# Splitting the first pair's terms, the output products and the last norm of a four-layer attention stack, with a new written order in layers 1 to 3

## The chip, the cores and the metric

The kernel runs on the 8 cores of one Trainium2 chip, each with its own part of the batch and no exchange between them. The metric is the device time of one execution, in microseconds (us), of the slowest core.

## The reference, cut to what matters

Four cross-attention layers follow each other on x of shape (16, 128, 256), all with the same context ctx of that shape. Each core has two batch elements.

```python
# layer 0: 16 heads of 64; features on axis 1 (128), length 256; weights of the two halves of the length differ
h = concat_i(Wqkv_i @ x[:, :, half_i] + Winj_i @ ctx[:, :, half_i])      # i = 0, 1
q, k, v = split(h);  p = softmax((q + r_w_bias) @ k * 64**-0.5);  x = norm(Wo @ (p @ v) + bo + x)
# layer 1: latents x attend to [ctx, x], 16 heads of 16, then RMS norm and an MLP (gelu, 1024 wide)
a = softmax(mask(q @ k / 16)) @ v @ out_w + out_b + x;  x = mlp(rmsnorm(a) * postnorm_w) + x
# layer 2: norm, 16 heads of 16 over ctx, then norm and an MLP
h = attention(ln(x), ctx) @ cproj_w + cproj_b + x;      x = h + mlp(ln(h))
# layer 3: 32 query heads of 8 over 8 key heads, then a norm
y = attention(x, ctx) @ Wo + bo + x
out = (y - mean(y)) * rsqrt(var(y) + eps) * gamma + beta
```

## The kernel before, in words

Everything is written out by hand: each engine has one list of steps, runs them in that order, and waits on semaphores. A step is a small function such as `scores(layer, b, u)`, where b is the batch element (0 or 1) and u a unit of heads.

**Layer 0** works through 8 pairs of heads. For each pair m the queries `q0_m` and keys `k0_m` are sums over s = 0 (x) and s = 1 (context) of three products of split numbers: each operand is a rounded part (`w_hi`, `z_hi`, made by ScalarE) and a remainder (`w_lo`, `z_lo`, made by VectorE; from pair 1 on GpSimd makes `w_lo`). `piece0("q", m)` and `piece0("k", m)` are 12 products each, two halves c of the length times two sources s times three terms; `piece0_v` makes the values from unsplit operands. For pair 0 the weights come in three transfers (`load_first(0..2)`: the queries' blocks, the keys', the values'), between them x and the context. Then follow scores (L456), row maximum (VectorE), exponential (ScalarE), normalizing (GpSimd), transposes (L478), values (L489) and the output product summed over all heads (`out0`, L511) into `acc_0` and `acc_1`, one per batch element.

**Layers 1 to 3** share steps: `scores` (TensorE), `scaled` and `row_max` (VectorE, L1140 and L1148), `exps` (ScalarE, L1599), in layer 1 `recips` (VectorE) and `normalize1` (GpSimd, L1802), in layers 2 and 3 instead `invert_sums` (L1155) after the values, `turn` (transposes, L577) with `copy_turned` (ScalarE, L1607), `values`, `copy_o` (VectorE, into `att`), `out_product` (L606), `add_attention` and `attention_moments` (VectorE), `inverse` (GpSimd: variance plus eps, L1810, and its power -1/2, L1813), a norm, and in layers 1 and 2 the MLP: `turn_norm`, `inner` (L680), `gelus`, `outer` (L689). `copy_v3`, `copy_k3`, `spread_k2` and `spread_k3` prepare the keys and values of layers 2 and 3, which depend on the context alone, and stand wherever the list has them; `values_in3` is the product for layer 3's values.

Small results go through three PSUM banks. The table `USES` gives each result its bank and its turn there: the next result in a bank waits until the one before has been copied. So the order of TensorE's list and the table belong together.

Of the kernel before, what the change touches and what calls it, by code (L numbers as in the profile page):

```python
# [14 lines left out]
P = 128  # L15
# [6 lines left out]
CH = 2  # L22
# [56 lines left out]
def bank_uses(order):  # L79

    count, out = [0, 0, 0], {}
    for name, bank in order:
# [15 lines left out]


def xattn_stack(nc, x, ctx_in, ctx_t, mask1, mask2, mask3, w0, wo0_t, wa1, wm1, wa2, wm2, wa3,  # L100
                cols, rows, ident_in, out):
    with ExitStack() as ctx:
# [126 lines left out]
        z_loaded = [sem(f"z_loaded{k}") for k in range(SRC)]  # L229
# [100 lines left out]
        def _(sp):  # L330
# [56 lines left out]
        def _(pe):  # L387
# [19 lines left out]

            def piece0(what, m):

                dst, k = begin(f"{what}0_{m}").rearrange("p (b l) -> p b l", b=B), m % 2  # L410
                sel = 0 if what == "q" else 1
                if m == 0:
                    pe.wait_ge(w_first_split, sel + 1)
                else:
                    pe.wait_ge(w_split, m)
                for c in range(CH):
                    at = slice(c * P, (c + 1) * P)
                    terms = [(w, z, s) for s in range(SRC) for w, z in ((w_hi, z_hi), (w_lo, z_hi), (w_hi, z_lo))]
                    for t, (w, z, s) in enumerate(terms):
                        if m == 0 and t % 3 == 0:  # L420
                            if s == 1 and c == 0 and what == "q":
                                stay_awake(LEN)
                            pe.wait_ge(z_split, s + 1)
                        mm = pe.matmul(dst[:, :, at], w[:, k, (sel * CH + c) * SRC + s, :], z[:, s, :, at],  # L424
                                       start=t == 0, stop=t == len(terms) - 1)
                end(f"{what}0_{m}", mm)

# [92 lines left out]
            piece0("q", 0)  # L520
            piece0("k", 0)
# [272 lines left out]
            pe.wait_ge(wo0_loaded, 16)  # L794
            scores0(TAIL + 2)
            values0(TAIL - 2)
            pe.wait_ge(wa1_loaded, 16)
            values0(TAIL - 1)
            pe.wait_ge(wa2_loaded, 16)
            pe.wait_ge(wa3_loaded, 16)  # L800
            scores0(TAIL + 3)
            start_sum(1)
            turn0(TAIL)
            start_sum(0)
            pe.wait_ge(ctx_loaded, 16 * B)
            turn0(TAIL + 1)
            out0(4, 5, 0)
            pe.wait_ge(pads_set, 3)
            out0(0, 1, 0)
            values0(TAIL)  # L810
            values0(TAIL + 1)
            out0(1, 2, 0)
            out0(6, 7, 0)
            turn0(TAIL + 2)
            out0(5, 6, 0)
            pe.wait_ge(ones_set, 4)
            pe.wait_ge(exp_done, N0)
# [12 lines left out]
            out0(2, 3, 1)  # L830
            out0(7, PAIRS, 1)
            k1(0)
            q1(0)
            q1(1)
            scores(1, 0, 0)
            keys2()
            scores(1, 0, 1)
            v1(1)
            scores(1, 0, 2)
            k1(1)  # L840
            scores(1, 0, 3)
            turn(1, 0, 0, (1,))
            turn(1, 0, 0, (0,))
            v1(0)
            scores(1, 1, 0)
            pe.wait_ge(wm1_loaded, 16)
            turn(1, 0, 1, (0,))
            turn(1, 0, 1, (1,))
            x1(1)
# [6 lines left out]
            values_in3()  # L856
            keys3()
            turn(1, 0, 3, (0,))
            turn(1, 0, 3, (1,))
            scores(1, 1, 3)  # L860
            values(1, 0, 3)
            turn(1, 1, 0, (1,))
            turn(1, 1, 0, (0,))
            out_product(1, 0)
            pe.wait_ge(wm2_loaded, 16)
            turn(1, 1, 1, (1,))
            turn(1, 1, 1, (0,))
# [6 lines left out]
            turn(1, 1, 3, (1,))  # L874
            values(1, 1, 3)
            inner(1, 0, 0)
# [6 lines left out]
            inner(1, 1, 1)  # L883
            l2in(0)
            outer(1, 1, 0)
# [10 lines left out]
            turn(2, 0, 1, (0,))  # L896
            turn(2, 0, 1, (1,))
            scores(2, 1, 1)
# [14 lines left out]
            outer(2, 0, 1)  # L913
            inner(2, 1, 0)
            l3in(0)
# [5 lines left out]
            outer(2, 1, 1)  # L921
            turn(3, 0, 0, (0,))
            scores(3, 0, 2)
            l3in(1)
            turn(3, 0, 1, (0,))
            turn(3, 0, 0, (1,))
            q3(1)
            turn(3, 0, 1, (1,))
            scores(3, 0, 3)
            values(3, 0, 0)  # L930
            turn(3, 0, 2, (0,))
            scores(3, 1, 0)
            values(3, 0, 1)
            turn(3, 0, 2, (1,))
            turn(3, 0, 3, (0,))
            scores(3, 1, 1)
            turn(3, 0, 3, (1,))
            values(3, 0, 2)
            turn(3, 1, 0, (0,))
            scores(3, 1, 2)  # L940
            turn(3, 1, 0, (1,))
            values(3, 0, 3)
            scores(3, 1, 3)
            turn(3, 1, 1, (0,))
            turn(3, 1, 1, (1,))
            out_product(3, 0)
            values(3, 1, 0)
            turn(3, 1, 2, (1,))
            turn(3, 1, 2, (0,))
            values(3, 1, 1)  # L950
            turn(3, 1, 3, (1,))
            turn(3, 1, 3, (0,))
# [6 lines left out]
        def _(dve):  # L959
# [69 lines left out]
            def split_z(s):  # L1029
                dve.wait_ge(z_hi_ready, s + 1)  # L1030
                nc.vector.tensor_tensor(z_lo[:, s], z_raw[:, s], z_hi[:, s].bitcast(F32), ALU.subtract).then_inc(z_split, 1)  # L1031
# [9 lines left out]
            for s in range(SRC):  # L1041
                split_z(s)
                split_first(s)
# [270 lines left out]


            row_max0(TAIL + 2)
            dve.wait_ge(row_loaded, 16)
            row_max0(TAIL + 3)
            copy_pt(TAIL)
            copy_pt(TAIL + 1)  # L1320
# [175 lines left out]
        def _(act):  # L1496
# [61 lines left out]
            for s in range(SRC):  # L1558
                round_z(s)
                round_first(s)  # L1560
# [439 lines left out]
```

## Time and profile before

| | |
|---|---|
| median of three runs | 237.37 us (236.62 to 237.71) |
| the profiled execution: time, span of its slowest core (core 5) | 237.79 us, 236.0 us |
| spans of the eight cores | 233.3 to 236.0 us |
| TensorE matmul busy (core 5) | 215.7 us, 91% |
| ScalarE, VectorE, GpSimd busy | 147.8, 146.4, 88.8 us |

The span is from a core's first instruction to its last; the time has 1.8 us around it. A group of rows says who was idle, for how long, and what ended the wait.

### The profile page before, as it was taken

How to read it: one execution, taken by the hardware profiler on the slowest of the kernel's cores; microseconds unless marked ns; L12 is line 12 of the kernel's file. 1: busy time of each engine (PE TensorE's matmuls, PEld its weight loads, DVE VectorE, ACT ScalarE, POOL GpSimd, SP SyncE). 2: the span in 40 equal slices, each digit the busy share in tenths (PEclk: the TensorE clock that was granted, in tenths of full speed). 3: DMA queues.
4: the chain of work that ended last, by engine and by line, in shares of the span. 5: the costliest groups of instructions: out<-in, count | busy, mean ns of one | idle time of the engine just before them, and what ended most of it. 6: DMA issues, size and time to landing. Idle time of an engine off the chain costs nothing.

```text
span 236.0 us, 5118 instructions; the slowest of 8 cores (233.3 to 236.0 us)
## 1 busy us (share of the span) xinstructions
PE 215.7 (91%) x1996; PEld 172.2 (73%) x1996; DVE 146.4 (62%) x299; ACT 147.8 (63%) x440; POOL 88.8 (38%) x90
## 2 busy tenths in 40 slices
PE   7598999999999999999999989978898989989861
PEld 3488979898898978887778878964567976645650
DVE  2257675565747551347898964347995508798863
ACT  4348687787694755223899974234795248999920
POOL 7047469484573516031669873212012400200101
PEclk9999999999999999999999999997999999999995
DMA  5646876866300000019910000000000000000001
GB/s 139 233 145 184 190 175 212 303 197 193 115 0 3 0 4 0 3 44 312 294 64 0 4 0 3 0 1 3 0 3 0 3 0 0 3 0 6 3 0 44
DMA packets 4696, 17.00 MB, mean 72 GB/s; under 512 B 704, under 2 KB 2496, under 8 KB 4032
## 3 DMA queue, kind: packets, MB, share of 16 engines
q1 hardware_dynamic: 4672, 16.68, 23.6%
q8 instruction: 16, 0.26, 0.4%
q14 instruction: 8, 0.07, 0.1%
HBM read 16.41 MB, written 0.26 MB: 71 GB/s over the span
## 4 chain that ended last, share of the span: by engine, by line
PE 71%; DVE 14%; ACT 6%; DMA 3%; issue 2%; POOL 2%; SPq 0%; POOLq 0%; DVEq 0%; ACTq 0%
PE ps_w L424 7%; PE ps_t L489 6%; PE ps_w L436 6%; PE ps_t L478 6%; PE ps_s L456 5%; PE ps_t L577 4%; PE ps_w L680 4%; PE ps_s L628 4%; PE ps_w L511 3%; PE ps_s L689 3%; PE ps_s L762 3%; DMA z_raw<-ctx_dram 3%; ACT probs L1599 3%; DVE probs L1140 3%; PE ps_w L689 2%
## 5 line engine op out<-in xcount | busy, mean ns | idle before, releaser
L1599 ACT ACTIVATE probs<-probs,negmax 128x128 f32<-128x128 f32 (+1 forms) x128 | 45.8, 420 | 9.6 <-DVE negmax L1148 9.5
L1795 POOL TENSOR_TENSOR probs<-probs,rsum 128x1024 f32<-128x1024 f32 (+1 forms) x16 | 29.4, 1842 | 32.2 <-DVE rsum L1005 29.7
L1544 ACT ACTIVATE probs<-ps_s,negmax 128x256 f32<-128x256 f32 x64 | 29.8, 481 | 11.2 <-DVE negmax L1000 8.5
L1148 DVE TENSOR_REDUCE negmax<-probs 128x4 f32<-128x512 f32 (+1 forms) x40 | 26.2, 673 | 0.2
L1607 ACT COPY pt<-ps_t 128x512 f32<-128x512 f32 x40 | 21.9, 580 | 4.0 <-PE ps_t L577 3.7
L577 PE MATMUL ps_t<-ident,probs 128*128 128x128 f32 x160 | 22.9, 280 | 1.5 <-ACT probs L1599 1.5
L577 PEld LDWEIGHTS ps_t<-ident,probs 128*128 128x128 f32 x160 | 17.4, 140 | 8.0 <-ACT probs L1599 4.8
L424 PE MATMUL ps_w<-z_hi,w_hi 128*128 128x256 f32 x64 | 19.0, 297 | 2.7 <-DVE z_lo L1031 2.7
L1785 POOL TENSOR_TENSOR w_lo<-w_raw,w_hi 128x1024 fp32r<-128x1024 f32 x7 | 16.6, 2375 | 11.5 <-ACT w_hi L1523 11.5
L1810 POOL TENSOR_SCALAR var_eps<-mv 128x1 f32<-128x1 f32 (+1 forms) x10 | 2.2, 221 | 48.2 <-DVE mv L1099 43.3
L1802 POOL TENSOR_TENSOR probs<-probs,rsum 128x512 f32<-128x512 f32 x16 | 16.4, 1040 | 10.2 <-DVE rsum L1176 10.2
L1000 DVE TENSOR_REDUCE negmax<-ps_s 128x4 f32<-128x1024 f32 x15 | 17.8, 1217 | 3.2 <-PE ps_s L456 3.2
L1140 DVE SCALAR_TENSOR_TENSOR probs<-ps_s,mask_t 128x512 f32<-128x512 f32 x24 | 15.9, 685 | 3.6 <-PE ps_s L628 2.7
L424 PE MATMUL ps_w<-z_hi,w_lo 128*128 128x256 f32 x64 | 18.1, 283 | 0.0
L424 PE MATMUL ps_w<-z_lo,w_hi 128*128 128x256 f32 x64 | 18.1, 283 | 0.0
L436 PE MATMUL ps_w<-w_raw,z_raw 128*128 128x128 f32 x128 | 16.7, 281 | 1.2 <-DVE q_lo L976 0.9
L436 PEld LDWEIGHTS ps_w<-w_raw,z_raw 128*128 128x128 f32 x128 | 15.3, 191 | 2.2 <-DVE q_lo L976 1.6
L478 PE MATMUL ps_t<-ident,probs 128*128 128x128 f32 x128 | 16.6, 273 | 0.0
L424 PEld LDWEIGHTS ps_w<-z_hi,w_hi 128*128 128x128 f32 x64 | 12.2, 190 | 6.0 <-DVE z_lo L1031 3.1
L1027 DVE COPY pt<-ps_t 128x512 f32<-128x512 f32 x16 | 11.0, 686 | 8.0 <-PE ps_t L478 8.0
L489 PE MATMUL ps_t<-pt,v 128*64 128x256 f32 x128 | 15.8, 386 | 0.0
L1552 ACT COPY pt<-ps_t 128x512 f32<-128x512 f32 x16 | 9.5, 592 | 9.7 <-PE ps_t L478 9.7
(156 smaller groups left out, 489.4 us busy)
## 6 DMA issues: line engine op xcount, KB each, us to landing
w_raw<-w_dram SPq DMA_DIRECT2D x7, 768.0 KB, 6.6
m_w<-wm_dram SPq DMA_DIRECT2D x2, 2048.0 KB, 13.4
a_w<-wa_dram SPq DMA_DIRECT2D x2, 1024.0 KB, 5.8
row<-rows_dram SPq DMA_DIRECT2D x1, 1376.0 KB, 8.2
w_raw<-w_dram SPq DMA_DIRECT2D x3, 256.0 KB, 5.6
a_w<-wa_dram SPq DMA_DIRECT2D x1, 704.0 KB, 5.4
wo<-wo_t_dram SPq DMA_DIRECT2D x1, 512.0 KB, 4.1
z_raw<-x_dram SPq DMA_DIRECT2D x1, 256.0 KB, 2.6
```

The lines of the kernel that those rows point to most:

```text
L424: mm = pe.matmul(dst[:, :, at], w[:, k, (sel * CH + c) * SRC + s, :], z[:, s, :, at], start=t == 0, stop=t == len(terms) - 1)
L436: mm = pe.matmul(dst[:, jt * P:(jt + 1) * P], z_raw[:, s, b, jt * P:(jt + 1) * P], w_raw[:, m % RAW, QK_BLOCKS + jt * SRC + s, :], start=s ...
L478: mm = pe.transpose(ps_t[:, jt, (h * CH + it) * P:(h * CH + it + 1) * P], probs[:, n % 4, at:at + P], ident[:])
L489: mm = pe.matmul(ps_t[HALF[h], n % 2, 0:LEN], v0[:, m % V_SLOTS, b, jt * P + h * 64:jt * P + (h + 1) * 64], pt[:, n % 2, jt, h * LEN:(h + ...
L577: mm = pe.transpose(ps_t[:, half, j * P:(j + 1) * P], probs[:, n % 4, at:at + P], ident[:])
L1000: nc.vector.tensor_reduce(negmax[:, n % 4, 0:4], ps_s[:, n % 2].rearrange("p h (i l) -> p (h i) l", i=CH), AX.X, ALU.max, negate=True).the ...
L1140: nc.vector.scalar_tensor_tensor(pv, split_heads(layer, ps_s[:, 0, half, :]), SCALE3 if layer == 3 else 1.0, mask_of(layer, b).broadcast_t ...
L1148: nc.vector.tensor_reduce(negmax[:, n % 4, half * heads:(half + 1) * heads], split_heads(layer, probs[:, n % 4, half * 512:(half + 1) * 51 ...
L1544: ins = nc.scalar.activation(probs[:, slot, j * LEN:(j + 1) * LEN], ps_s[:, n % 2, h, it * LEN:(it + 1) * LEN], ACT.Exp, bias=negmax[:, sl ...
L1599: ins = nc.scalar.activation(part, part, ACT.Exp, bias=negmax[:, n % 4, j:j + 1], scale=1.0, accum_out=psum_row[:, n % 4, j:j + 1] if laye ...
L1607: nc.scalar.copy(pt[:, number(layer, b, u) % 2, half, :], ps_t[:, half, :]).then_inc(pt_copied[half], 1)
L1795: nc.gpsimd.tensor_tensor(pv, pv, rsum[:, n % 4, first:4].unsqueeze(2).broadcast_to(list(pv.shape)), ALU.mult).then_inc(probs_ready, 1)
```

## The change

- First pair: the weight blocks are stored with the source s outermost, so that `load_first(0)` brings both queries' and keys' blocks for x, `load_first(1)` those for the context. Both go ahead of the context, which comes in two transfers of half the length each, with a rounding and a remainder step for each half. TensorE runs all 12 products of x for q and k before the wait for the context, then half c = 0 of both, then half c = 1.
- `out_product`: the wait for the last heads' `att` is split in two, so that the product with the first half of the heads' features waits for those heads alone.
- `last_norm`: (y - mean) * gamma stands ahead of the wait for GpSimd's power.
- The lists of all engines in layers 1 to 3 and the bank table are new. Among the moves: `values_in3` and `copy_v3` go from layer 1 to the end of layer 2's MLP; `k1(0)` and `q1(0)` go ahead of the last three output products of batch element 1; `spread_k2(0, 0)` goes ahead of layer 1's first normalizing, `spread_k3(1)` to right behind an `inverse` of layer 2; `last_norm(0)` goes ahead of the last `invert_sums`; `inner(1, 0, 0)` ahead of `values(1, 1, 3)`.

```diff
             sp.dma_start(z_raw[:, 0], x.rearrange("b d l -> d b l")).then_inc(z_loaded[0], 16)
             load_first(0)
-            sp.dma_start(z_raw[:, 1], ctx_in.rearrange("b d l -> d b l")).then_inc(z_loaded[1], 16)
             load_first(1)
+            for c in range(CH):
+                at = slice(c * P, (c + 1) * P)
+                sp.dma_start(z_raw[:, 1, :, at], ctx_in.rearrange("b d l -> d b l")[:, :, at]).then_inc(z_loaded[1 + c], 16)
...
+            def terms0(dst, what, m, c, s):
+
+                at, sel = slice(c * P, (c + 1) * P), 0 if what == "q" else 1
+                for t, (w, z) in enumerate(((w_hi, z_hi), (w_lo, z_hi), (w_hi, z_lo))):
+                    mm = pe.matmul(dst[:, :, at], w[:, m % 2, (s * 2 + sel) * CH + c, :], z[:, s, :, at],
+                                   start=s == 0 and t == 0 and c == 0, stop=s == SRC - 1 and t == 2, skip_group_check=True)
+                return mm
...
+            def first_pieces():
+
+                dst = {what: begin(f"{what}0_0").rearrange("p (b l) -> p b l", b=B) for what in "qk"}
+                pe.wait_ge(z_split, 1)
+                pe.wait_ge(w_first_split, 1)
+                for what in "qk":
+                    for c in range(CH):
+                        terms0(dst[what], what, 0, c, 0)
+                stay_awake(LEN)
+                pe.wait_ge(w_first_split, 2)
+                for c in range(CH):
+                    pe.wait_ge(z_split, 2 + c)
+                    for what in "qk":
+                        mm = terms0(dst[what], what, 0, c, 1)
+                        if c == CH - 1:
+                            end(f"{what}0_0", mm)
...
                 dst = begin(name)
-                pe.wait_ge(o_copied, number(layer, b, (U1, U2, U3)[layer - 1] - 1) + 1)
                 for t in range(2):
+
+                    last = t if layer == 2 else 2 * t + 1
+                    pe.wait_ge(o_copied, number(layer, b, last) + 1)
                     mm = pe.matmul(dst[:, 0:FEAT], att[:, b, t * TOK:(t + 1) * TOK], w[:, t, :], start=t == 0, stop=t == 1)
...
             def last_norm(b):
 
-                inverse(b)
+                dve.wait_ge(var_ready[b], n_var[b])
                 nc.vector.scalar_tensor_tensor(stage_n[:, b, :], stage_x[:, b, :], mv[:, b, 0, 0:1], row_of("gamma", FEAT),
                                                ALU.subtract, ALU.mult).then_inc(final_scaled[b], 1)
                 dve.wait_ge(final_scaled[b], 1)
+                inverse(b)
```

Three places in the lists, as they stand in the built programs. On TensorE at the start of the program, before (L424 is a product of `piece0`, L406 a product with zeros that keeps the engine busy):

```order
L406 MATMUL ps_s<-probs 128x512 x2
L424 MATMUL ps_w<-z_hi,w_hi 128x2x128 [waits z_split,w_first_split]
L424 MATMUL ps_w<-z_hi,w_lo 128x2x128
L424 MATMUL ps_w<-z_lo,w_hi 128x2x128
L406 MATMUL ps_s<-probs 128x256
L424 MATMUL ps_w<-z_hi,w_hi 128x2x128 [waits z_split]
```

and now, from the 9th of the 12 products of x on (L414 is `terms0`, L408 the product with zeros):

```order
L414 MATMUL ps_w<-z_lo,w_hi 128x2x128
L414 MATMUL ps_w<-z_hi,w_hi 128x2x128
L414 MATMUL ps_w<-z_hi,w_lo 128x2x128
L414 MATMUL ps_w<-z_lo,w_hi 128x2x128
L408 MATMUL ps_s<-probs 128x256
L414 MATMUL ps_w<-z_hi,w_hi 128x2x128 [waits z_split,w_first_split]
L414 MATMUL ps_w<-z_hi,w_lo 128x2x128
L414 MATMUL ps_w<-z_lo,w_hi 128x2x128
L414 MATMUL ps_w<-z_hi,w_hi 128x2x128
```

Three products stood ahead of the wait for the context and 21 behind it; now it is 12 and 12.

On GpSimd in layer 2, before (`k_m_64` is written by `spread_k3`, `res_a` and `res_m` by the residual steps, `var_eps` and `rstd` by `inverse`):

```order
L1835 TENSOR_TENSOR res_m<-stage_x,row 128x256 [waits w_copied1]
L1810 TENSOR_SCALAR var_eps<-mv 128x1 [waits var_ready0]
L1813 TENSOR_TENSOR rstd<-var_eps,minus_half 128x1 [waits eps_added0]
L1835 TENSOR_TENSOR res_a<-stage_y,row 128x256 [waits w_copied2]
L1835 TENSOR_TENSOR res_m<-stage_x,row 128x256 [waits w_copied1]
L1810 TENSOR_SCALAR var_eps<-mv 128x1 [waits var_ready1]
L1813 TENSOR_TENSOR rstd<-var_eps,minus_half 128x1 [waits eps_added1]
L1818 TENSOR_TENSOR k_m_64<-ks,col 128x512 [waits w_copied1]
```

and now:

```order
L1845 TENSOR_TENSOR k_m_64<-ks,col 128x512 [waits w_copied2]
L1837 TENSOR_SCALAR var_eps<-mv 128x1 [waits var_ready0]
L1840 TENSOR_TENSOR rstd<-var_eps,minus_half 128x1 [waits eps_added0]
L1845 TENSOR_TENSOR k_m_64<-ks,col 128x512 [waits w_copied2]
L1862 TENSOR_TENSOR res_m<-stage_x,row 128x256 [waits w_copied1]
L1837 TENSOR_SCALAR var_eps<-mv 128x1 [waits var_ready1]
L1840 TENSOR_TENSOR rstd<-var_eps,minus_half 128x1 [waits eps_added1]
L1862 TENSOR_TENSOR res_m<-stage_x,row 128x256 [waits w_copied1]
```

Behind the `rstd` of element 0 stood a 128x256 residual; now the 128x512 `spread_k3(1)` stands there. On TensorE at the end of the program, before (L606 is `out_product(3, 1)`):

```order
L776 MATMUL ps_s<-pt,vpad 32x128
L777 MATMUL ps_s<-pt,ones 32x128
L606 MATMUL ps_w<-a_w,att 128x256 [waits o_copied,w_copied1]
L606 MATMUL ps_w<-a_w,att 128x256
L102 UNCONDITIONAL_BRANCH
```

and now:

```order
L793 MATMUL ps_s<-pt,vpad 32x128
L794 MATMUL ps_s<-pt,ones 32x128
L623 MATMUL ps_w<-a_w,att 128x256 [waits o_copied,w_copied0]
L623 MATMUL ps_w<-a_w,att 128x256 [waits o_copied]
L102 UNCONDITIONAL_BRANCH
```

The last product has a wait of its own, so that the one ahead of it can start earlier.

## Rows read from the trace of the kernel before

**Rows 1.** Spans and mean granted clock: the slowest core and the next

```profile
core 5: 236.0 us, clock 0.980
...
core 7: 234.8 us, clock 0.987
```

**Rows 2.** Busy time by stretch, core 5: from:to, length, busy of each engine, clock

```profile
104.00:136.00 32.00, 31.87 (x264) 24.80 (x267) 26.83 (x64) 24.58 (x81) 19.72 (x22) 1.00 0.42 133
...
160.00:197.00 37.00, 33.38 (x310) 24.41 (x306) 23.95 (x47) 21.88 (x61) 5.65 (x9) 0.95 0.01 1
197.00:225.50 28.50, 26.48 (x315) 16.96 (x315) 24.17 (x44) 27.06 (x81) 2.19 (x4) 1.00 0.01 2
```

**Rows 3.** Two of TensorE's waits, core 5: total us, times, longest

```profile
PE ps_s L613 <- DVE stage_n L1109: 0.6, 1, 0.6
...
PE ps_w L436 <- DVE k_lo L976: 0.2, 1, 0.2
```

**Rows 4.** Timeline of the first pair, core 5: start, length, engine, line, operation

```profile
8.07 0.62 ACT L1508 CAST z_hi<-z_raw 128x512 fp32r<-128x512 f32 x1 [3.10 <-DMA z_raw<-ctx_dram]
...
9.47 0.39 PE L424 MATMUL ps_w<-z_hi,w_hi 128*128 128x256 f32 x1 [2.66 <-DVE z_lo L1031]
...
10.90 0.69 ACT L1528 ACTIVATE q_hi<-ps_w,col 128x512 fp32r<-128x512 f32 x1 [1.58 <-PE ps_w L424]
...
12.54 2.35 PE L436 MATMUL ps_w<-w_raw,z_raw 128*128 128x128 f32 x16 [0.30 <-DVE q_lo L976]
...
12.98 0.69 DVE L976 SCALAR_TENSOR_TENSOR k_lo<-ps_w,k_hi 128x512 fp32r<-128x512 f32 x1 [0.50 <-ACT k_hi L1533]
```

**Rows 5.** Chain that ended last, core 7: start, length, what

```profile
5.92 7.25 DMA w_raw<-w_dram
```

**Rows 6.** Timeline of layer 1, core 5

```profile
113.97 1.99 PE L598 MATMUL ps_s<-h_t,a_w 128*128 128x256 f32 x8
...
115.90 1.13 PE L628 MATMUL ps_s<-ks,q_m 32*128 32x256 f32 x8
...
126.39 1.10 PE L710 MATMUL ps_s<-a_w,h_t 128*128 128x64 f32 x8
...
139.93 1.08 PE L641 MATMUL ps_s<-pt,vpad 128*32 128x128 f32 x32 [0.33 <-ACT pt L1607]
```

**Rows 7.** Timeline: norms on VectorE beside GpSimd's work, core 5

```profile
151.73 0.41 DVE L1109 TENSOR_SCALAR stage_n<-stage_y,mv,rstd 128x256 f32<-128x256 f32 x1 [0.98 <-POOL rstd L1813]
...
177.65 0.72 POOL L1835 TENSOR_TENSOR res_a<-stage_y,row 128x256 f32<-128x256 f32 x1
...
177.86 0.66 DVE L1109 TENSOR_SCALAR stage_n<-stage_x,mv,rstd 128x256 f32<-128x256 f32 x1
...
184.94 1.04 POOL L1818 TENSOR_TENSOR k_m<-ks,col 128x512 f32<-128x512 f32 x1
185.00 1.12 DVE L1109 TENSOR_SCALAR stage_n<-stage_x,mv,rstd 128x256 f32<-128x256 f32 x1 [0.99 <-POOL rstd L1813]
```

**Rows 8.** Timeline between layers 2 and 3, core 5

```profile
188.39 0.42 DVE L1254 TENSOR_TENSOR stage_y<-ps_w,res_m 128x256 f32<-128x256 f32 x1 [1.00 <-PE ps_w L689]
...
190.96 1.09 PE L751 MATMUL ps_w<-lat_t,a_w 128*64 128x128 f32 x16 [0.61 <-DVE lat_t L1304]
```

**Rows 9.** ScalarE's waits for VectorE from 197 to 226 us, core 5

```profile
ACT probs L1599 <- DVE negmax L1148: 1.4, 3, 0.6
```

**Rows 10.** Timeline of the end, core 5

```profile
230.76 0.42 DVE L1215 TENSOR_TENSOR stage_x<-ps_w,res_a 128x256 f32<-128x256 f32 x1 [0.52 <-PE ps_w L606]
...
231.68 0.18 DVE L1099 BATCH_NORM_AGGREGATE mv<-stats 128x2 f32<-128x6 f32 x1
232.85 0.48 DVE L1309 SCALAR_TENSOR_TENSOR stage_n<-stage_x,mv,row 128x256 f32<-128x256 f32 x1 [0.99 <-POOL rstd L1813]
```

**Rows 11.** The last output product on core 5 and on core 0

```profile
229.34 1.38 PE L606 MATMUL ps_w<-a_w,att 128*128 128x256 f32 x4 [1.89 <-DVE att L1170]
...
226.98 1.10 PE L606 MATMUL ps_w<-a_w,att 128*128 128x256 f32 x4 [1.89 <-DVE att L1170]
```

More of the change, by code:

```diff
@@ L226, in xattn_stack @@
         amask = sb("amask", [P, B, TOK])
-        z_loaded = [sem(f"z_loaded{k}") for k in range(SRC)]
+        z_loaded = [sem(f"z_loaded{k}") for k in range(1 + CH)]
         col_loaded = sem("col_loaded")
@@ new lines, in piece0 @@
+            def piece0(what, m):
+                dst = begin(f"{what}0_{m}").rearrange("p (b l) -> p b l", b=B)
+                pe.wait_ge(w_split, m)
+                for c in range(CH):
+                    for s in range(SRC):
+                        mm = terms0(dst, what, m, c, s)
+                end(f"{what}0_{m}", mm)
+            def first_pieces():
[13 more added lines that the diff above has]
+                            end(f"{what}0_0", mm)
@@ L913, in _ @@
             outer(2, 0, 1)
+            values_in3()
+            l3in(0)
             inner(2, 1, 0)
-            l3in(0)
             q3(0)
@@ L1038, in split_first @@
                                         ALU.subtract).then_inc(w_first_split, 1)
-            for s in range(SRC):
-                split_z(s)
-                split_first(s)
+            split_z(0)
+            for k in range(SRC):
+                split_first(k)
+            for c in range(CH):
+                split_z(1 + c)
             dve.wait_ge(col_loaded, 16)
@@ L1329, in _ @@
             apply0(0)
-            moments0(1)
-            apply0(1)
             copy_q1(0)
             spread_q1(0)
-            copy_q1(1)
-            spread_q1(1)
+            moments0(1)
             scaled(1, 0, 0, (0,))
@@ L1344, in _ @@
             row_max(1, 0, 1, (1,))
+            scaled(1, 0, 2, (0,))
+            row_max(1, 0, 2, (0,))
             recips(1, 0, 0, 1)
-            scaled(1, 0, 2, (0,))
+            recips(1, 0, 1, 0)
             scaled(1, 0, 2, (1,))
-            row_max(1, 0, 2, (0,))
-            recips(1, 0, 1, 0)
+            recips(1, 0, 1, 1)
             row_max(1, 0, 2, (1,))
-            recips(1, 0, 1, 1)
+            recips(1, 0, 2, 0)
             scaled(1, 0, 3, (0,))
-            recips(1, 0, 2, 0)
+            copy_q1(1)
+            row_max(1, 0, 3, (0,))
+            recips(1, 0, 2, 1)
             scaled(1, 0, 3, (1,))
-            row_max(1, 0, 3, (0,))
+            spread_q1(1)
             row_max(1, 0, 3, (1,))
-            copy_v1(0)
-            recips(1, 0, 2, 1)
             scaled(1, 1, 0, (0,))
@@ L1444, in _ @@
             copy_l3in(0)
+            copy_v3()
             scaled(3, 0, 0, (0,))
@@ L1556, in copy_o0 @@
                 nc.scalar.copy(att0[:, n, :], ps_t[:, n % 2, 0:LEN]).then_inc(o_copied, 1)
-            for s in range(SRC):
-                round_z(s)
-                round_first(s)
+            round_z(0)
+            for k in range(SRC):
+                round_first(k)
+            for c in range(CH):
+                round_z(1 + c)
             act.wait_ge(col_loaded, 16)
@@ L1875, in _ @@
             spread_q1(0)
+            spread_k2(0, 0)
             normalize1(0, 0, 0)
@@ L1878, in _ @@
             normalize1(0, 1, 0)
+            spread_q1(1)
             normalize1(0, 1, 1)
@@ L1887, in _ @@
             normalize1(1, 0, 1)
-            spread_k2(1, 0)
             normalize1(1, 1, 0)
@@ L1896, in _ @@
             residuals1(1)
+            inverse(1, 1, EPS1, ms_ready, 1)
+            inverse(0, 1, EPS2, var_ready, V2)
+            spread_k2(0, 1)
+            spread_k2(1, 0)
             spread_k2(1, 1)
-            inverse(1, 1, EPS1, ms_ready, 1)
-            spread_k2(0, 0)
             residual2(0)
-            inverse(0, 1, EPS2, var_ready, V2)
+            residual2(1)
             inverse(1, 1, EPS2, var_ready, V2)
             spread_k3(0)
-            spread_k2(0, 1)
+            inverse(0, 1, EPS2, var_ready, V3)
+            spread_k3(1)
             residual2_m(0)
-            inverse(0, 1, EPS2, var_ready, V3)
-            residual2(1)
+            inverse(1, 1, EPS2, var_ready, V3)
             residual2_m(1)
-            inverse(1, 1, EPS2, var_ready, V3)
-            spread_k3(1)
+            residual3(0)
             residual3(1)
-            residual3(0)
             inverse(0, 1, EPS3, var_ready, V4)
```

252 lines of the change are left out of this document (120 added, 132 removed), and 12 rows, old and new, of the table USES.

## The prediction, made before the changed kernel ran

> **What bounds the kernel now.** I read the cores first [rows 1]: core 5 ends at 236.0 us, the next, core 7, at 234.8. Core 5's granted clock is 0.980, and of the stretches in [rows 2] the one from 160 to 197 us has 0.95, where the neighbours have 1.00. So part of core 5's lead over core 7 is a half-rate stretch of TensorE, and the profiled execution, at 237.79 us, stands 0.42 above the median of 237.37. Its time is its span plus 1.8 us.
>
> Then TensorE's idle time by stretch, as length less busy [rows 2]. From 104 to 136 us, in layer 1, it is 0.13 us of 32: TensorE bounds there, and only work taken from its list, or a later stage kept supplied, saves time. From 160 to 197 it is 3.62: chains through a norm. From 197 to 225.5, in layer 3, TensorE has 2.02 idle but ScalarE only 28.50 - 27.06 = 1.44, so ScalarE bounds, and its waits are nearly all for a row maximum [rows 9]. Behind 225.5 TensorE is idle for most of the time, and the end is a chain: VectorE's att, the output product, the moments, GpSimd's power, the two last steps.
>
> Last the first pair [rows 4]: the context lands at 8.07, is rounded until 8.69, and TensorE, idle for 2.66 us, goes on at 9.47 with 21 products.
>
> **The change part by part**, against the profiled execution's 237.79 us.
>
> *A. First pair.* The last of four equal transfers goes on landing when it did, but it is now the context's second half. I assume that the context's place goes to the weights, landing at 8.07, and that the halves are there by 8.7. ScalarE rounds weights until 8.69 and the halves (0.37 each, an estimate from 0.62 for the whole, with its fixed part) until 9.45; VectorE's remainders, 0.69 for the weights and about 0.42 for a half, end near 10.2. TensorE then has three products of q and three of k left. In [rows 4] nine products were followed by `q_hi` 1.43 us after their start at 9.47, so six products less, at 0.12 each ((1.43 - 0.39) / 9, the last taking 0.39), `q_hi` starts 0.7 us after 10.2: at 10.9, as before. No gain for q, and the values' products of element 0, which wait for q's copy, still start near 12.5. But k's last product comes 3 products behind q's and no longer 12, so ScalarE goes straight from `q_hi` to `k_hi`, and `k_lo` ends about 0.5 earlier than 12.98 + 0.69. The second half of the values' products waited 0.2 us for it [rows 3]: that is the gain. On core 7 even this is hidden, since the second pair's weights, which landed 7.25 us after 5.92 [rows 5], are the last to arrive there. Value: -0.25. Bounds: -0.7 (all six spared products and the wait) and +0.5 (the halves land late).
>
> *B. Layer 1.* `values_in3` leaves a stretch in which TensorE bounds: 1.1 us [rows 6]. `inner(1, 0, 0)` fills the 0.33 us in which `values(1, 1, 3)` waited. Going ahead of element 1's last output products, `k1(0)` and `q1(0)` start the first scores earlier. Against this stands the queue on GpSimd: `spread_k2(0, 0)` waits for `copy_k2`, and all 16 normalizations wait behind it. By [rows 6] scores take 1.1 us and a product of the size of `k1`, `v1` or `k2` 1.9 to 2.0. Behind the first scores' start stand two scores, `v1` and `k2`, 5.9 us; then the copy and the spread, about 2 (the spread alone 1.04 [rows 7]), and two normalizations, about 1 each: 10. The first transposes come behind four scores, three large products and `q1`, about 11.2. That is about 1 us of slack. So I take most of the gain, -0.8. Bounds: -1.4 (both in full) and 0 (ScalarE and GpSimd take the place of TensorE).
>
> *C. Layer 2.* `out_product(2, 0)` may start with its first half: 0.16 us of wait gone. But [rows 7] show what a norm on VectorE costs beside GpSimd: 0.41 us alone, 0.66 beside a 128x256 residual, 1.12 beside a 128x512 spread. `spread_k3(1)` now stands right behind the power for element 0, so `normalize(2, 0)` should take 1.12 and not 0.66, and TensorE waits for it already [rows 3]: +0.46. `residual2(1)` stands ahead of element 1's `inverse` and delays it by about 0.12. Sum +0.4. Bounds: -0.2 (only the product's wait, no overlap) and +0.7.
>
> The Trainium skill, "SBUF — State Buffer", section "Who interferes with whom", says that VectorE and GpSimd share one pair of ports, and that whichever instruction starts first holds it to its end while the other stands still. By that rule the norm waits for the whole spread; the rows agree, 1.12 being about 1.04 and what is left of 0.41 after an overlapping start.
>
> *D. Between layers 2 and 3.* `values_in3` (1.1) now stands ahead of `l3in(0)`, and covers the copy of `y2`, which takes 0.42 [rows 8]; it costs its 1.1. `inner(2, 1, 0)` stands behind `l3in(0)` and hides the 0.61 us wait for `lat_t` [rows 8]. Net +0.5; bounds 0 and +1.1. `copy_v3` falls into idle time of VectorE.
>
> *E. Layer 3.* ScalarE's waits in this stretch, 1.4 us in three [rows 9], are what a better order can take back, less some 0.4 that belongs to the layer's start; at the end one more transposed copy stands behind the last exponential, but the last transposes no longer wait. I take -0.6. Bounds -1.0 and, since a new order can also place a wait, +0.6.
>
> *F. The last output product.* It waited 1.89 us for att and `stage_x` starts 1.42 us after it [rows 11, 10]. Half of the product now runs while VectorE makes att. On core 0, at full clock, the pair took 1.10, so half of it is 0.5 off; on core 5 the clock fell during the product (1.38), and a single one, which ends before the fall, would save 0.9. Value -0.75, bounds -0.45 and -0.95.
>
> *G. gamma first.* A 0.5 us step moves out of the chain: the mean is there at 231.86, the power is ready when the step starts at 232.85 [rows 10], and the step of 0.48 fits between. But it would run beside GpSimd's two small steps, reading two tensors of SBUF, an overlap that no row shows. If GpSimd stands still for it, the power comes 0.45 later and nothing is won. Bounds -0.5 and 0; I take -0.3. `last_norm(0)` moves into 2 us of VectorE's idle time: nothing.
>
> The same page of the skill, same section, says that an instruction of VectorE with two SBUF inputs contends with one of GpSimd that reads SBUF. By it G gives nothing when VectorE starts first, and the sum would be 0.3 higher.
>
> Sum: -0.25 - 0.8 + 0.4 + 0.5 - 0.6 - 0.75 - 0.3 = -1.8, so 236.0 for an execution like the profiled one, and 237.37 - 1.8 = 235.6 us for the median.
>
> **The rivals.** (1) *As worked out*, about 235.6: 0.50. The terms at the end are sure, the others come from rows of neighbours.
>
> (2) *Only the end gains.* Layers 1 to 3 balance: what leaves TensorE in layer 1 is given back at D, the new waits are as long as the old, A is hidden by the second pair's weights as on core 7. Left are F and G, -1.05: 236.3. For it: layer 1 also has ScalarE 77% and VectorE 84% busy [rows 2]; against it: the removed wait in B and the one in D are plain. 0.27.
>
> (3) *More comes free*: B, E and F at their lower bounds. Then -1.8 - 0.6 - 0.4 - 0.2 = -3.0, about 234.4: 0.13.
>
> (4) *Slower.* GpSimd's queue in layer 1. If `copy_k2`, which stands behind two exponentials on ScalarE, and then the second element's `spread_q1`, which waits for `copy_q1(1)` behind a `scaled` on VectorE, hold the normalizations back by more than the 1 us of slack, TensorE waits at every transpose until GpSimd, at 1.04 us a half, has caught up. Each us beyond the slack costs one. The gain is used up from 1.8 + 1.0 = 2.8 us of lateness on; with 4.2 the time is 238.8. For it: the queue runs in order and three steps of other engines stand ahead. Against: GpSimd is busy for 19.7 of 32 us only [rows 2]. 0.10.
>
> **How the numbers follow.** About 0.5%, 1.2 us, is what a measurement of this kernel can tell from no change: faster means under 236.18, slower over 238.56. Case 1 lies mostly below 236.18 (0.42 of its 0.50), case 2 mostly in between (0.18 of 0.27), case 3 wholly below, case 4 half above (0.05, with some of it left in between). Faster 0.42 + 0.09 + 0.13 = 0.64, slower 0.07 with 0.02 for a half-rate stretch in every run, same 0.29. The likeliest case alone runs from 234.6 to 236.4. The range must take in case 2 and reach towards 3 and 4: 234.0 to 237.3.
>
> **What would show each step.** A: TensorE's second pair starts at most 0.3 us earlier on core 5, not at all on core 7. B: layer 1's scores start 0.8 us earlier relative to the end of the sums, and no wait of TensorE in layer 1 over 0.3. C: element 0's norm in layer 2 at 1.1 us. D: no wait for `lat_t` ahead of `q3(0)`. E: ScalarE idle under 1.0 us in layer 3. F: from att to `stage_x` 0.75 us or less. G: `stage_n` begins right behind the aggregate, and GpSimd's two steps keep their places, so that the last step starts about 1.0 us behind the aggregate's end, where `stage_n` starts now. I am wrong if GpSimd's normalizations hold TensorE in layer 1, or if a half-rate stretch comes to the slowest core of each execution.

## The result and the profile after

The changed kernel takes 233.68 us (233.58 to 233.69 in three executions), the kernel before on the same chip 237.53: ratio 0.985, 95% interval 0.981 to 0.989. The forecast was 235.6, range 234.0 to 237.3. The sign was right; the time lies 0.3 below the range and 1.9 below the forecast. On other chips the ratio was 0.988 (0.984 to 0.993) and 0.986 (0.981 to 0.991), about 3.0 us, and the times, 235.0 and 234.5, lie inside the range. One execution of the four, 266.9 us, had half a chip at a lower clock and is left out.

The spans and clocks after, where [rows 1] had 236.0 and 234.8:

```profile
core 3: 231.9 us, clock 0.984
...
core 5: 231.8 us, clock 0.996
...
core 7: 231.3 us, clock 0.994
```

The slowest core now stands 0.6 us above the mean of the eight (231.3), where core 5 stood 1.9 above 234.15. So of the profiled pair's 4.1 us, 2.85 came on all cores, 1.25 from the slowest core alone.

For the part on all cores I compare cores without a half-rate stretch near 160 us (some 3 us in which the granted clock is 0.5, TensorE at 1.2 in place of 2.4 GHz): core 3 of before with core 7 of after. The view of one line's instructions gives its times, name, durations and, behind the comma, the first and the last start. Before: the last scores of layer 0, the scores of layer 2, those of layer 3.

```profile
L456 PE MATMUL ps_s<-k_hi,q_hi x64: 274/280/384, 14.4 to 85.2; 64*128 64x256 f32 x64
L720 PE MATMUL ps_s<-k_m,qs x16: 589/626/693, 159.0 to 169.4; 64*128 64x512 f32 x16
L762 PE MATMUL ps_s<-k_m,q_st x32: 587/640/692, 192.3 to 215.8; 32*128 32x512 f32 x32
```

After, the same three:

```profile
L472 PE MATMUL ps_s<-k_hi,q_hi x64: 274/280/384, 14.1 to 84.9; 64*128 64x256 f32 x64
L737 PE MATMUL ps_s<-k_m,qs x16: 589/626/693, 157.1 to 166.5; 64*128 64x512 f32 x16
L779 PE MATMUL ps_s<-k_m,q_st x32: 587/625/692, 190.8 to 215.3; 32*128 32x512 f32 x32
```

From layer 0's last scores to layer 2's first it is 1.6 less, from there to layer 3's first 0.4 more. Until layer 0's last scores these two cores differ by only 0.3, less than the cores of one execution differ among themselves. The same milestones, with the last reciprocal of sums, the last `stage_x` and the last `stage_y`, cut every run below into five stages. Their lengths agree within 0.1 us from core to core where no half-rate stretch falls into them. S1 starts with the last of layer 0's scores of any of their three terms, 0.2 behind the row shown.

| core without a stretch, of | S1: layer 0's scores to layer 2 | S2: layer 2 to 3 | S3: layer 3 to last reciprocal | S4: to `stage_x` | S5: to `stage_y` | sum |
|---|---|---|---|---|---|---|
| before | 73.6 | 33.3 | 33.6 | 2.9 | 2.6 | 146.0 |
| after | 72.0 | 33.7 | 33.0 | 2.4 | 2.4 | 143.5 |
| orders_only | 72.9 | 34.2 | 33.3 | 2.9 | 2.6 | 145.9 |
| parts_only | 73.6 | 33.2 | 33.8 | 2.7 | 2.4 | 145.7 |
| halves_undone | 72.9 | 34.2 | 32.9 | 2.9 | 2.4 | 145.4 |
| halves_in_layer_3_only | 72.9 | 34.2 | 33.0 | 2.4 | 2.4 | 144.9 |
| start_undone | 72.0 | 33.7 | 33.3 | 2.4 | 2.4 | 143.9 |
| gamma_undone | 72.0 | 33.7 | 33.0 | 2.4 | 2.6 | 143.7 |
| k1_q1_back | 72.9 | 33.7 | 32.9 | 2.4 | 2.4 | 144.4 |
| v3_in_layer_1 | 72.6 | 33.6 | 32.9 | 2.4 | 2.4 | 144.0 |
| spread_late | 72.0 | 33.4 | 33.0 | 2.4 | 2.4 | 143.2 |
| v3_in_gap | 72.0 | 33.6 | 32.9 | 2.4 | 2.4 | 143.4 |
| filled_own_bank | 72.0 | 32.9 | 33.0 | 2.4 | 2.4 | 142.6 |

The end, core 7 after, timeline of TensorE and VectorE (start, length, operation, idle before), beside [rows 10, 11]:

```profile
223.56 0.70 PE L623 MATMUL ps_w<-a_w,att 128*128 128x256 f32 x2
...
225.43 0.70 PE L623 MATMUL ps_w<-a_w,att 128*128 128x256 f32 x2 [1.17 <-DVE att L1192]
```

```profile
226.16 0.42 DVE L1237 TENSOR_TENSOR stage_x<-ps_w,res_a 128x256 f32<-128x256 f32 x1 [0.79 <-PE ps_w L623]
...
227.08 0.18 DVE L1121 BATCH_NORM_AGGREGATE mv<-stats 128x2 f32<-128x6 f32 x1
227.30 0.48 DVE L1331 SCALAR_TENSOR_TENSOR stage_n<-stage_x,mv,row 128x256 f32<-128x256 f32 x1
228.61 0.48 DVE L1335 SCALAR_TENSOR_TENSOR stage_y<-stage_n,rstd,row 128x256 f32<-128x256 f32 x1 [0.83 <-POOL rstd L1840]
```

Two of four products remain behind `att`; `stage_x` starts 0.73 us after their start, where [rows 10, 11] had 1.42. Gamma's step now follows the aggregate. In layer 3 ScalarE's three waits for a row maximum, 1.4 us in [rows 9], became two (core 7, 191 to 224 us):

```profile
ACT probs L1626 <- DVE negmax L1170: 0.6, 2, 0.3
```

### The profile page after: what moved, and what is told of

Its sections match the earlier page's. It is cut to its first block, busy times and chain, and to the rows that moved or that the text cites. A ratio compares the mean times of both kernels' runs of the same rounds, so it can differ in the third digit from the quotient of the medians.

```text
span 231.9 us, 5124 instructions; the slowest of 8 cores (230.7 to 231.9 us)
## 1 busy us (share of the span) xinstructions
PE 215.3 (93%) x1996; PEld 172.6 (74%) x1996; DVE 146.1 (63%) x300; ACT 147.5 (64%) x441; POOL 89.0 (38%) x90
## 4 chain that ended last, share of the span: by engine, by line
PE 72%; DVE 13%; ACT 9%; DMA 2%; issue 2%; POOL 1%; SPq 0%; POOLq 0%; DVEq 0%; ACTq 0%
PE ps_w L414 7%; PE ps_t L505 7%; PE ps_w L452 6%; PE ps_t L494 6%; PE ps_w L706 5%; PE ps_s L472 5%; ACT probs L1626 4%; PE ps_t L592 4%; PE ps_s L645 4%; PE ps_s L697 3%; DVE probs L1162 3%; PE ps_w L527 3%; PE ps_w L697 3%; PE ps_s L613 3%; PE ps_w L613 2%; PE ps_s L779 2%
## 5 line engine op out<-in xcount | busy, mean ns | idle before, releaser
L1569 ACT ACTIVATE probs<-ps_s,negmax 128x256 f32<-128x256 f32 x64 | 29.9, 484 | 11.8 <-DVE negmax L1017 8.5
L414 PE MATMUL ps_w<-z_hi,w_hi 128*128 128x256 f32 x64 | 19.4, 302 | 0.5 <-DVE z_lo L1050 0.5
L414 PE MATMUL ps_w<-z_lo,w_hi 128*128 128x256 f32 x64 | 18.1, 283 | 0.0
L414 PE MATMUL ps_w<-z_hi,w_lo 128*128 128x256 f32 x64 | 18.1, 283 | 0.0
L706 PE MATMUL ps_w<-m_w,gelu_t 128*128 128x256 f32 x64 | 15.3, 383 | 0.0
```

Of the source, the lines that this page charges most:

```text
L414: mm = pe.matmul(dst[:, :, at], w[:, m % 2, (s * 2 + sel) * CH + c, :], z[:, s, :, at], start=s == 0 and t == 0 and c == 0, stop=s == SRC ...
L706: mm = pe.matmul(dst[:, 0:FEAT], gelu_t[:, b, t, :], w2s[layer][:, t, :], start=t == 0, stop=t == IC - 1)
L1569: ins = nc.scalar.activation(probs[:, slot, j * LEN:(j + 1) * LEN], ps_s[:, n % 2, h, it * LEN:(it + 1) * LEN], ACT.Exp, bias=negmax[:, sl ...
```

## The experiments

Each was timed in 3 to 5 rounds. "Mean span" is that of all eight cores, "lead" how far the slowest stands above it; over the chips that of before ran from 234.0 to 234.6 us, so differences of a few tenths are read from the stages.

**Orders against parts.** orders_only has every new order and undoes A, F and G; parts_only has A, F and G in the old orders.

> The kernel of before once more, beside the next three. It tells what the same chip gives it, how many of its executions have a half-rate stretch near 160 us, and how far its slowest core stands ahead of the mean of its cores. Theory S (the slowest core): where no core has the stretch, the time is about 236.6 and the slowest core's span at most 1.0 us over the mean; where one has it, about 237.4 and some 1.9 over it. Theory O (the order alone): lead and stretch do not matter, all executions lie within 0.3 us of 237.4.

Measured: 238.17 us, ratio to the shared runs of before 1.003 (1.000 to 1.006). The slowest core stood 1.9 over the mean (234.6), and 22 of 96 cores in the executions had a clock under 0.985. But the two executions without such a core did not fall to 236.6; they took 238.4 and 238.8, the latter with a core of clock 0.992 that ended at 237.0. Theory S holds in part.

> The kernel of after once more. Both theories expect a ratio near 0.985, 233.7 us. Theory S expects a lead of the slowest core over the mean of at most 0.8 us in each execution, and no execution more than 0.3 us over the others on account of a half-rate stretch. Theory O expects the same lead as before, about 1.9 us where a core has the stretch.

Measured: ratio 0.988 (0.984 to 0.993), 235.0 us, mean span 231.9, lead 1.2 (0.9 to 1.6), not the 0.8 at most of theory S. So the small lead of the first executions was in part luck.

> The orders of layer 0's end and of layers 1 to 3 as after; the first pair, the output products and the last norm as before. Main theory (the orders saved more than the 0.5 us of my B to E, above all at the passage from layer 0 to layer 1): 234.7 us, a gain of about 2.8 over before (1.6 in B, -0.4 for C and D, 0.6 in E, about 1.0 of the slowest core's lead). Rival P (the other parts gave more than I took): 235.7 or more, as the orders then give only 1.8.

> The kernel of before with the first pair, the output products by halves of the heads and gamma first as after, all orders as before. Main theory: the sum of A, F and G, 0.2 + 0.5 + 0.3 = 1.0 us under before, 236.4. Rival P: 2.0 us under before, 235.4. If orders and parts add up, the two gains together are the whole 3.9; if they overlap, their sum is larger than it.

Measured: orders_only 0.999 (0.996 to 1.002), parts_only 0.999 (0.996 to 1.003). **Both theories fell, the main one of orders_only by 2.8 us**: neither half of the change saves anything that its time can tell from nothing, and together they save 3. By the sums of the stages parts_only is 0.3 ahead of before (S4 and S5), orders_only 0.0. The stages say where: under the old orders the output products by halves of the heads ("the halves" from here on) leave S1 and S2 as they were; under the new orders without them S1 is 0.9 longer than after and S2 0.5. Waits of TensorE (us in all, times, longest) on core 3 of orders_only, from 128 to 150 us:

```profile
PE ps_w L606 <- DVE att L1163: 0.8, 2, 0.6
PE ps_w L613 <- DVE stage_n L1230: 0.3, 1, 0.3
```

On core 7 of after, the same stretch:

```profile
PE ps_w L630 <- DVE stage_n L1252: 0.3, 1, 0.3
```

In layer 1 the new VectorE list sets `copy_o(1, 0, 1)` and `copy_o(1, 0, 3)`, which make `att`, each behind a row maximum that followed it before. The next runs show that this is free only if half of the output product can run meanwhile.

**The halves of the heads.**

```diff
+                pe.wait_ge(o_copied, number(layer, b, (U1, U2, U3)[layer - 1] - 1) + 1)
                 for t in range(2):
-                    last = t if layer == 2 else 2 * t + 1
-                    pe.wait_ge(o_copied, number(layer, b, last) + 1)
```

> After, with each output product waiting for all heads as before, everything else as after. The last runs showed that the new orders alone save nothing. New theory H: the new orders rely on the halves in all three layers, 0.9 us in layer 1, 0.5 in layer 2, 0.3 in layer 3 and 0.5 at the end; mean span of the cores 231.9 + 2.2 = 234.1, time about 237.0. Rival E: the halves are worth only what they save at the end, 0.5 us, and the first pair and gamma hold the rest: mean span 232.4, time 235.4.

> After, with the output products of layers 1 and 2 waiting for all heads, those of layer 3 by halves. Theory H: 0.9 + 0.5 = 1.4 us over after, mean span 233.3, time 236.3, with waits of TensorE for att in layer 1 of about 1.5 us. Rival E: as after, mean span 231.9, time 234.9.

Measured: halves_undone 0.9945 (0.991 to 0.998), mean span 233.7; halves_in_layer_3_only 0.992 (0.990 to 0.995), 233.1; after on another chip 231.9. Theory H holds: 0.9 in S1, 0.5 in S2, 0.5 in S4. Its 0.3 in layer 3 is not there (S3 32.9 without halves, 33.0 with), and the waits for att in layer 1 sum to 0.8, not to 1.5. In all the halves are worth 1.9 us in this order, and apart from 0.16 in layer 2 I had priced them at the end alone. The stages also close: orders_only 145.9, less 0.3 for the start (in S3) and 0.2 for gamma, is halves_undone, 145.4; less 1.9 for the halves, it is after, 143.5. On core 7 of halves_in_layer_3_only, from 128 to 200 us, two more waits belong to layer 2, the first being 0.9 in after, the second 0.2:

```profile
PE ps_w L630 <- DVE stage_n L1131: 1.3, 1, 1.3
...
PE ps_w L623 <- DVE att L1189: 0.7, 1, 0.7
```

**Start and gamma.** start_undone takes back the transfers, roundings, `terms0` and `first_pieces`. gamma_undone is

```diff
-                dve.wait_ge(var_ready[b], n_var[b])
+                inverse(b)
                 nc.vector.scalar_tensor_tensor(stage_n[:, b, :], stage_x[:, b, :], mv[:, b, 0, 0:1], row_of("gamma", FEAT),
...
                 dve.wait_ge(final_scaled[b], 1)
-                inverse(b)
```

> After, with the loads, the rounding and the products of the first pair in the order of before. Theory H: the first pair is worth 0.2 us at the start of the last scores of layer 0 on the median core: mean span 232.1, time 235.1. Rival A (the start was the term that I took too small): 1 us or more over after, mean span 232.9, time 235.9.

> After, with the last norm's step with gamma waiting for the power, as before. Theory H: 0.25 us over after, all of it between the last addition of attention and the last step (2.65 for 2.4 us); mean span 232.15. Rival G0 (GpSimd stands still for VectorE's step, nothing is won): as after, 0.0.

Measured: start_undone 0.990 (0.986 to 0.993), mean span 232.2; gamma_undone 0.988 (0.984 to 0.993), 232.1. Both near theory H in size (0.4 and 0.2 by the stages). But the start's 0.3 is not at the start: on most cores S1 begins as late as in gamma_undone, of the same chip (85.2 to 85.7), and the 0.3 is in S3, in steps that are the same in both. There VectorE waits in start_undone (core 0) where in gamma_undone, of the same chip, it did not:

```profile
214.84 0.96 DVE L1157 RECIPROCAL sums_inv<-ps_s 128x128 f32<-128x128 f32 x1 [0.44 <-PE ps_s L779]
```

TensorE's products ahead of it stand where they do in gamma_undone, 0.16 us shifted, so the releaser that the row names is not late. What held VectorE stays open; the first pair's rework moved no work of layer 3. It is no accident of one run: orders_only, the other kernel with the old start under the new orders, has the same wait of 0.45 and S3 of 33.3, and halves_undone, with the new start, has neither.

What the new start does change is how often a core comes late out of layer 0. Over the profiled cores of all these kernels, 5 of 32 with the old start had a half-rate stretch between 9 and 13 us, behind the wait for the context, and started their last scores at 86.9 to 87.5; the other 27 did so at 84.7 to 85.9. With the new start none of 112 had that stretch. Core 7 of before_again (stretch, length, busy of TensorE's products and weight loads, VectorE, ScalarE, GpSimd, clock, and two columns on DMA):

```profile
9.00:13.00 4.00, 4.00 (x21) 4.00 (x22) 1.37 (x2) 0.69 (x1) 0.00 (x0) 0.57 0.50 144
```

So the first pair's rework acts on the slowest core, where my term A had looked at the usual one. No run times this apart.

**Layer 1's moves.**

```diff
-            k1(0)
-            q1(0)
             out0(4, 5, 1)
             out0(0, 1, 1)
             out0(7, PAIRS, 1)
+            k1(0)
+            q1(0)
```

> After, with k1(0) and q1(0) behind the last output products of layer 0, as before. My prediction took most of B's gain from here. Theory F (they fill a wait for q1's copy and spread): TensorE waits 0.9 us for q_m ahead of the first scores, and as it bounds layer 1 the end comes 0.9 later: mean span 232.8 for after's 231.9. Rival N (in the kernel before, q1(1) covered that copy already, so nothing but the place of work changed): mean span within 0.3 of after.

> After, with values_in3 and its copy in layer 1. From the first scores of layer 1 to the first of layer 2 I expect 1.0 us more (TensorE bounds there), from there to the first of layer 3 0.6 less, as the copy of y2 is then uncovered (0.4): in all +0.4, mean span 232.3, which would be term D's part of the gain. Rival Z (v3 only changes place): +0.0, as the earlier stretch and the later one each count it in full.

Measured: k1_q1_back 0.991 (0.988 to 0.994), mean span 232.3, S1 0.9 longer: theory F, as a statement on the new order. The first scores (core 0) then wait, which they do not in after:

```profile
103.97 1.05 PE L613 MATMUL ps_w<-h_t,a_w 128*128 128x128 f32 x8
105.86 1.13 PE L645 MATMUL ps_s<-ks,q_m 32*128 32x256 f32 x8 [0.84 <-DVE q_m L1220]
```

But the kernel before had `k1(0)`, `q1(0)`, `q1(1)` and then the first scores, so that `q1(1)` covered that copy; the new order sets `q1(1)` later. The 0.9 is therefore the price of taking one move out of the new order, and no gain over the kernel before.

v3_in_layer_1 (values_in3 behind `values(1, 1, 1)`) 0.990 (0.987 to 0.993), mean span 232.1: S1 longer by 0.6, not 1.0, and S2 shorter by 0.1, not 0.6. So `values_in3` costs only 0.1 between layers 2 and 3, and its removal from layer 1 gives 0.6.

**The norm beside the spread, and TensorE's gap.**

```diff
-            spread_k3(1)
             residual2_m(0)
+            spread_k3(1)
```

> After, with spread_k3(1) on GpSimd behind residual2_m(0), so that element 0's norm in layer 2 runs beside the 128x256 residual and no longer beside the 128x512 spread. Theory C (the norm waits for the spread): its step takes 0.66 in place of 0.97 us and the first scores of layer 3 come 0.3 earlier: mean span 231.6. Rival R: the residual is then what holds it, and the spread meets element 1's steps: no difference, 231.9.

Measured: ratio 0.986 (0.984 to 0.989) and 233.71 us, mean span 231.0, S2 shorter by 0.3: theory C, by the stage. Element 0's norm of layer 2, core 7 of after, and core 0 of spread_late:

```profile
174.26 0.97 DVE L1131 TENSOR_SCALAR stage_n<-stage_x,mv,rstd 128x256 f32<-128x256 f32 x1
```

```profile
174.09 0.65 DVE L1131 TENSOR_SCALAR stage_n<-stage_x,mv,rstd 128x256 f32<-128x256 f32 x1
```

> A new version: after, with values_in3 (1.03 us of TensorE) between l2in(1) and scores(2, 0, 1), where TensorE waited 0.97 us for VectorE, its copy in a wait of VectorE of 1.5 us in layer 2, and the banks behind it renamed. Theory V: the stretch from the first scores of layer 2 to the first of layer 3 is 0.5 us shorter (1.0 less v3, 0.45 more for y2's copy), mean span 231.4, and as TensorE is busier ahead of 160 us no core shows the half-rate stretch there (after and its variants had one on 9 of 56 profiled cores). Rival W: the products push VectorE's chain of layer 2 back by as much as they fill, mean span 231.9 or more.

Measured: 0.987 (0.984 to 0.990), 233.7 us, mean span 231.3, S2 only 0.1 shorter. The gap was filled, none of the eight profiled cores had the stretch, and none of the 48 in six executions a mean clock under 0.985: theory V on the clock, not on the time. With `values_in3` gone from there, TensorE waits 0.52 us for `y2` ahead of `l3in(0)`. Stretches of core 3 of after (from:to, length, busy of TensorE's products, weight loads, VectorE, ScalarE, GpSimd, granted clock):

```profile
158.00:160.00 2.00, 1.02 (x4) 0.37 (x6) 2.00 (x4) 0.14 (x1) 0.00 (x0) 0.89 0.00 0
160.00:162.00 2.00, 2.00 (x8) 0.91 (x5) 1.87 (x5) 2.00 (x8) 0.00 (x0) 0.50 0.03 8
```

(core 7 of after, at full clock throughout, also has 1.02 of 2 us busy at this place) and the same of core 0 of v3_in_gap:

```profile
158.00:160.00 2.00, 1.86 (x16) 1.44 (x14) 1.89 (x4) 0.00 (x0) 0.00 (x0) 1.00 0.00 0
160.00:162.00 2.00, 1.90 (x15) 1.32 (x12) 2.00 (x5) 1.97 (x7) 0.00 (x0) 1.00 0.00 0
```

> After once more. Theory S: mean span of the cores 231.5 to 231.9, and 1 to 2 of 8 cores of an execution at a granted clock under 0.985, which makes the slowest core's lead 0.9 or more. Rival O: no such cores, lead 0.6 as in the first executions of after.

> v3_in_gap and spread_late together. If they add up, the first scores of layer 3 come 33.3 us behind those of layer 2 (after 33.7), mean span 0.4 under after's, and no core has the stretch. Rival: with the norm earlier the wait for y2 in front of l3in(0) grows by what the norm gives, and it is 33.6 as in v3_in_gap.

> gap_and_late, and a quarter of inner(2, 1, 0), 0.5 us, ahead of l3in(0), where TensorE waited 0.52 us for y2 in v3_in_gap. Theory Y (that wait is what bound): 0.4 us less again, 32.9 from the first scores of layer 2 to those of layer 3, mean span 0.8 under after's, time 233.5 with a lead of at most 0.8. Rival X (ScalarE's gelus and VectorE bound there): as gap_and_late, 33.3.

Measured: after_third 0.986 (0.981 to 0.991), mean span 231.7, lead 0.9, as theory S. gap_and_late 0.985 (0.979 to 0.991), mean span 231.4, S2 33.3: the two add up. filled_everywhere 0.983 (0.978 to 0.987), mean span 231.3, S2 33.3, theory X by the number. But the moved quarter had itself waited, since its bank was y2's:

```profile
185.59 0.71 PE L697 MATMUL ps_w<-stage_t,m_w 128*128 128x128 f32 x4 [0.52 <-DVE stage_y L1278]
```

> filled_everywhere with a2_1 in the bank of in2_1, so that the quarter of inner(2, 1, 0) no longer waits for y2's bank. Theory Y (the wait of 0.52 us in front of l3in(0) bounds): the first scores of layer 3 come 32.9 us behind those of layer 2, for 33.3 in gap_and_late; mean span 230.9, time 233.5. Rival X (the later chain over ScalarE and VectorE bounds): still 33.3.

Measured (the banks of the results behind `a2_1` are renamed too): 0.984 (0.978 to 0.990), 233.15 us, mean span 230.9, S2 32.9: theory Y. The quarter now fills the wait (core 0):

```profile
184.32 0.61 PE L697 MATMUL ps_w<-stage_t,m_w 128*128 128x128 f32 x4
185.00 0.44 PE L630 MATMUL ps_s<-ident,stage_y 128*128 128x128 f32 x2
```

By mean span and by stages it is 0.8 to 0.9 us ahead of after; the intervals of the two ratios overlap.

## Why the prediction was wrong, by its steps

Two steps failed: the term B was mis-sized, and the slowest core's lead stood in no term.

**A**, -0.25: -0.3, but not by the mechanism, so the size is luck. On the usual core nothing is gained at the start; the 0.3 appears in layer 3.

**B**, -0.8 with bound -1.4: measured -1.6 (S1). **This is the term of the sum that failed**: it was taken at half its size. I took "most of the gain", and held a queue on GpSimd against it that nothing showed. S1 on core 3 of before and on core 7 of after (columns as above):

```profile
85.45:159.02 73.57, 71.28 (x600) 59.01 (x597) 43.88 (x118) 42.22 (x133) 33.21 (x41) 1.00 0.19 58
85.09:157.10 72.01, 70.25 (x592) 58.17 (x589) 42.92 (x110) 42.37 (x133) 34.83 (x43) 1.00 0.18 59
```

TensorE's busy time falls by 1.0, which is `values_in3`, and its idle time from 2.3 to 1.8: the 0.33 ahead of `values(1, 1, 3)`, and 0.1 each ahead of `q1(1)` and in a wait for a norm. So the two sources that B named came in full, and a little more. The moves of `k1(0)` and `q1(0)` and the halves gave little or nothing over the kernel before in this stage, which waited for neither `q_m` nor `att` there. They were what the other moves of the new order needed: without them it loses 0.9 each. The halves stood in none of B's terms, and this dependence is what the prediction did not see.

**C and D**, together +0.9: measured +0.4. The spread's overlap costs what I said in kind (0.97 us for 0.66, and 0.3 when moved away). D's +0.5 was wrong: `values_in3` covers y2's copy and costs only 0.1 there, as v3_in_layer_1 shows. And the halves save 0.5 in layer 2, not 0.16, of what the new order costs without them (S2 of orders_only: 34.2). I also read [rows 7] too strictly: a norm that stood still for GpSimd's whole step would end 0.41 us behind it, but beside the residual and beside the spread there, and in after, it ends only 0.14 to 0.15 behind.

**E**, -0.6: S3 fell by 0.6, but only 0.3 of it by the order (orders_only); the other 0.3 is the one counted at A.

**F**, -0.75: -0.5 at the end, near the smaller of its bounds, -0.45 (1.10 us for four products at full clock, [rows 11]). In layers 1 and 2 the halves hold 1.4 us more, which the new order would lose without them.

**G**, -0.3: -0.2. VectorE's step lies beside GpSimd's first, which shows the price; on core 7 of after:

```profile
227.35 0.51 POOL L1837 TENSOR_SCALAR var_eps<-mv 128x1 f32<-128x1 f32 x1 [6.69 <-DVE mv L1121]
227.94 0.57 POOL L1840 TENSOR_TENSOR rstd<-var_eps,minus_half 128x1 f32<-128x1 f32 x1
```

Without overlap the first of these took 0.22 us in layer 2. So 0.3 of the 0.5 us of gamma's step is lost again, and the last step starts 1.35 us behind the aggregate's end, not the 1.0 that I had named. The Trainium skill ("SBUF — State Buffer", "Who interferes with whom") has the two engines share a port pair that one of them locks; the trace agrees in kind for this pair of steps and for the norm beside the spread, but not for the whole length: the step lost 0.29 us, and VectorE's took 0.48. With a full stop G would have given nothing, and gamma_undone shows 0.2.

The terms as measured: -0.3 - 1.6 + 0.4 - 0.3 - 0.5 - 0.2 = -2.5, against -1.8. By themselves they would have given 235.0 us (237.5 - 2.5), inside the range. Rival (3), "more comes free", with 234.4, was nearest by the number, but of its three terms at their bounds only B reached it. The rest of the 3.85, about 1.3, is close to the 1.25 by which the slowest core's lead fell in the profiled pair. **This is the second step that failed: the sum put the lead at nothing**, although the prediction began with it, and it took the time out of the range. In part it was luck. Over the later runs the lead was 1.2 and 0.9 us in after beside 1.2 to 1.9 in before, so about 0.5 of the 1.3 repeats.

Half-rate stretches near 160 us are one part of the lead: 7 of 24 profiled cores had one under the old orders, 12 of 88 under the new ones, and none of 32 where the gap was filled. Over all executions a mean clock under 0.985 was shown by 134 of 656 cores of before, by 12 of 104 of after, and by 0 of 168 where the gap was filled. (That is a rougher measure: it also counts a stretch at 9 to 13 us, and the three cores of parts_only with a stretch near 160 us show 0.988 and 0.989.) A stretch also costs less: the scores of layer 2 take 11.8 us with it and 10.4 without in before, 10.3 and 9.4 in after.

The other part is cores that come out of layer 0 about 2 us late. With the old start these were the five with a stretch at 9 to 13 us. With the new start there were three, of full clock: core 5 of after_again (last scores at 87.0, core 4: 85.0) and cores 6 and 7 of gamma_undone. There ScalarE waits for the weights of a later pair to land, up to 2.5 us at once on the first and 3.7 and 4.0 us on the others; on all other profiled cores such a wait was 2.4 us at most. Core 5 of after_again, from 52 to 68 us, where core 4 has no such wait:

```profile
ACT w_hi L1548 <- DMA w_raw<-w_dram: 4.8, 2, 2.5
```

Why those transfers were late stays open.

## What to carry to other kernels

Price an edit in the order it will stand in, not in the old one: a wait of 0.2 us or none before says nothing of what splitting it is worth once its producer has been moved behind other work. When a change has an order and a mechanism in it, run both halves alone first; here they gave 0.0 and 0.3 us by the stages, and 2.5 together. And taking one move out of the new order shows what that order needs, not what the move gained over the old one: `k1(0)` and `q1(0)` are worth 0.9 by the first and at most 0.1 by the second. And a filler needs a buffer of its own: the quarter of `inner` in y2's bank waited for the very thing that it was to cover.

## What the runs showed that I had not expected

- Filling a TensorE gap of 0.97 us with 1.0 us of work cost and gained nearly nothing itself (S2 33.6 for 33.7), but none of the eight profiled cores fell to 1.2 GHz there. The busy time ahead of the fall was 1.02 of 2 us, with the filler 1.86; all eight cores of after have 1.02 there and one of them fell, so the gap alone does not decide it.
- GpSimd's one-column step took 0.51 us beside a 128x256 step of VectorE, 0.22 alone.
- Steps of VectorE that no edit touched, in layer 3, came 0.3 us later in start_undone and in orders_only, the two kernels with the old start under the new orders; no view names a cause.
